# Dilated attention with a third value buffer, and its mixing moved one item back

### What is the reference?

```python
xs = x[:, global_idx, :]                       # every second token of a segment of 128: 64 tokens
qh = xs.reshape(b, n_seg, k, NUM_HEADS, HEAD_DIM)          # 16 heads of 8
scores = jnp.einsum('bsqhd,bskhd->bshqk', qh, qh) * scale
attn = jax.nn.softmax(scores, axis=-1)
seg_out = jnp.einsum('bshqk,bskhd->bsqhd', attn, qh)
...
a_denoms = a_os.sum(axis=-1)
sums = jnp.zeros((n,), o_b.dtype).at[idx_b].add(den_b)
alphas = den_b / sums[idx_b]
return jnp.zeros((n, d), o_b.dtype).at[idx_b].add(o_b * alphas[:, None])
...
x = _layernorm(x + _L2_attn_ref(x), axis=-1)
```

### Which lines change?

VB gets a third buffer, and ScalarE's value copies of item n wait for the products of item n-3 instead of n-2. VectorE handles the products of item n-3 in step n instead of those of n-2. The two operations that read the bank O (reciprocal and multiplication) now stand ahead of the maxima and differences of item n; the rest of the mixing stays behind them. Normalization and the last transposes move one item back as well.

```diff
-        VB = m.sb("VB", [P, 2, 2, 8, 2, W1])
+        VB = m.sb("VB", [P, 3, 2, 8, 2, W1])
...
-        LN_LAG, TURN_LAG = 3, 4
+        MIX_LAG, LN_LAG, TURN_LAG = 3, 4, 5
...
-                                                  VB[:, p, s, c, :, :].rearrange("k h d -> k (h d)"), start=True, stop=True)
+                                                  VB[:, i % 3, s, c, :, :].rearrange("k h d -> k (h d)"), start=True, stop=True)
...
             for n in range(NI + LN_LAG):
+                if 0 <= n - MIX_LAG < NI:
+                    i = n - MIX_LAG
+                    dve.wait_ge(o_done, i + 1)
+                    o_ps = O.rearrange("q (h d) -> q h d", h=16)
+                    nc.vector.reciprocal(rec[:, :].rearrange("q (h d) -> q h d", d=1), o_ps[:, :, HD2:W1]).then_inc(rec_done, 1)
+                    dve.wait_ge(rec_done, i + 1)
+                    nc.vector.tensor_tensor(AO[:, :, :], o_ps[:, :, 0:HD2],
+                                            rec[:, :].rearrange("q (h d) -> q h d", d=1).to_broadcast([P, 16, HD2]), ALU.mult)\
+                      .then_inc(ao_ready, 1)
                 if n < NI:
...
-                if 0 <= n - 2 < NI:
-                    i, p = n - 2, (n - 2) % 2
-                    dve.wait_ge(xtok_ready, i + 1)
+                if 0 <= n - MIX_LAG < NI:
+                    i, p = n - MIX_LAG, (n - MIX_LAG) % 2
                     if due(count := i - 1):
                         dve.wait_ge(xn_ready, count)
+                    dve.wait_ge(xtok_ready, i + 1)
                     nc.vector.bn_stats(BS[:, p, 1, :], x_tok[:, 2 * i + 1, :]).then_inc(bn_done, 1)
-                    dve.wait_ge(o_done, i + 1)
-                    o_ps = O.rearrange("q (h d) -> q h d", h=16)
-                    nc.vector.reciprocal(rec[:, :].rearrange("q (h d) -> q h d", d=1), o_ps[:, :, HD2:W1]).then_inc(rec_done, 1)
-                    dve.wait_ge(rec_done, i + 1)
-                    nc.vector.tensor_tensor(AO[:, :, :], o_ps[:, :, 0:HD2],
-                                            rec[:, :].rearrange("q (h d) -> q h d", d=1).to_broadcast([P, 16, HD2]), ALU.mult)\
-                      .then_inc(ao_ready, 1)
...
                     act_eng.wait_ge(xt_done, i + 1)
-                    if due(count := i - 1):
+                    if due(count := i - 2):
                         act_eng.wait_ge(o_done, count)
...
-                        nc.scalar.activation(VB[half, p, hp, :, hp, 0:HD2], direct, ACT.Copy)
-                        cp = nc.scalar.activation(VB[half, p, 1 - hp, :, hp, 0:HD2], moved, ACT.Copy)
+                        nc.scalar.activation(VB[half, i % 3, hp, :, hp, 0:HD2], direct, ACT.Copy)
+                        cp = nc.scalar.activation(VB[half, i % 3, 1 - hp, :, hp, 0:HD2], moved, ACT.Copy)
```

### Where does the old version spend its time?

One profiled execution on the slowest core, in us unless ns is written; L12 is line 12 of the kernel. 1 busy time (PEld: TensorE's weight loads), 2 busy tenths in 40 slices (PEclk: granted clock), 3 DMA queues, 4 the chain that ended last, 5 costly groups with the idle time before them and its releaser, 6 DMA issues. The chain is left out here.

```text
span 2101.8 us, 39932 instructions
## 1 busy us (share of the span) xinstructions
PE 1780.7 (85%) x14208; PEld 1278.7 (61%) x14208; DVE 1077.7 (51%) x3392; ACT 861.9 (41%) x1849; POOL 856.0 (41%) x1273
## 2 busy tenths in 40 slices
PE   6999999999969899999996039992777985897698
PEld 3676766676657577777775028771555652665476
DVE  4666676666637555555554003335664332253555
ACT  3656566666625343444341014334441334443221
POOL 1444444444416434444442764445444454024032
PEclk9999999999969899999996569995667996997799
DMA  7000000000030000000001122214101211000000
GB/s 279 1 2 1 2 1 2 1 1 1 1 127 0 1 2 2 2 2 2 2 2 2 52 61 59 58 36 145 46 2 20 74 62 28 1 1 1 0 18 23
DMA packets 56744, 59.18 MB, mean 28 GB/s; under 512 B 20786, under 2 KB 50771, under 8 KB 55523
## 3 DMA queue, kind: packets, MB, share of 16 engines
q1 hardware_dynamic: 48898, 40.45, 6.4%
q0 software_dynamic: 6656, 13.74, 1.9%
q10 hardware_dynamic: 1008, 2.56, 0.3%
HBM read 40.90 MB, written 23.28 MB: 31 GB/s over the span
## 5 line engine op out<-in xcount | busy, mean ns | idle before, releaser
L1554 POOL TENSOR_TENSOR att_E<-att_E,att_rec 128x256 f32<-128x256 f32 x128 | 78.4, 613 | 335.4 <-DVE att_rec L1475 335.4
L1447 DVE CUSTOM_DVE_ANT_0 att_E<-att_S,later_keys 128x128 f32<-128x128 f32 (+1 forms) x512 | 152.3, 354 | 93.8 <-PE att_S L1345 89.7
L1518 ACT ACTIVATE att_E<-att_E,att_mx 128x128 f32<-128x128 f32 (+1 forms) x512 | 189.2, 443 | 5.2 <-DVE att_mx L1447 5.2
L1134 DVE TENSOR_TENSOR ffn_H<-ffn_up_ps,ffn_G 128x704 f32<-128x704 f32 (+1 forms) x72 | 56.9, 792 | 247.2 <-ACT ffn_G L1023 241.5
L1511 ACT ACTIVATE att_PT<-att_T 128x768 f32<-128x768 f32 x128 | 103.7, 810 | 171.9 <-PE att_T L1355 171.9
L1201 POOL DMA_INDIRECT back<-ffn_YS,ffn_XG x112 | 107.2, 957 | 144.6 <-DVE ffn_YS L1149 127.0
L1849 POOL TENSOR_TENSOR att_E<-att_E,att_mx 128x512 f32<-128x512 f32 x64 | 66.7, 1042 | 176.3 <-DVE att_mx L1758 174.3
L954 PE MATMUL ffn_up_ps<-w_f_up,ffn_XGT 128*128 x368 | 131.9, 498 | 3.8 <-DVE ffn_H L1134 2.6
L1555 POOL TENSOR_TENSOR att_E<-att_E,att_rec 128x512 f32<-128x512 f32 x128 | 133.0, 1039 | 0.0
L1466 DVE COPY att_QK<-att_pj 128x512 f32<-128x512 f32 x128 | 88.5, 691 | 62.9 <-PE att_pj L1382 62.9
L1023 ACT ACTIVATE ffn_G<-ffn_up_ps 128x704 f32<-128x704 f32 (+1 forms) x72 | 48.7, 677 | 175.0 <-PE ffn_up_ps L954 175.0
(11 more groups left out here) (346 smaller groups left out, 4230.4 us busy)
## 6 DMA issues: line engine op xcount, KB each, us to landing
ffn_XG<-rows SPq DMA_DIRECT2D x112, 65.0 KB, 1.9
ffn_XS<-back SPq DMA_DIRECT2D x24, 256.0 KB, 4.9
rows<-in_f_pad SPq DMA_DIRECT2D x1, 4680.0 KB, 29.3
w_f_up<-in_f_up SPq DMA_DIRECT2D x1, 2816.0 KB, 11.8
rows<-in_f_pad SPq DMA_DIRECT2D x1, 2600.0 KB, 36.4
w_f_up<-in_f_up SPq DMA_DIRECT2D x1, 2304.0 KB, 8.3
xT_a<-in_xT SPq DMA_DIRECT2D x1, 2048.0 KB, 11.3
x_tok<-in_x_tok SPq DMA_DIRECT2D x1, 2048.0 KB, 15.7
```

Of the source, the lines that this page charges most:

```text
L1447: nc.vector.tensor_tensor_reduce(E[:, g % NE, h, cols], S[:, h, cols], hidden, 1.0, 3e38, ALU.add, ALU.min, mx[:, g % 2, h, q:q + 1]).then ...
L1518: ex = nc.scalar.activation(e, e, ACT.Exp, bias=mx[:, g % 2, h, q:q + 1], scale=-1.0)
```

### How fast was the old version?

| | before |
|---|---|
| median of 3 runs | 2105.11 us (2103.55 to 2106.91) |
| profiled execution | 2103.58 us |
| its span | 2101.8 us |
| TensorE busy | 1780.7 us, 85% of the span |
| VectorE busy | 1077.7 us |
| ScalarE busy | 861.9 us |
| GpSimd busy | 856.0 us |
| the layer with the change | about 1461 to 1579 us of the span |

### What happened to the run time?

New time over old: 0.9829, so faster.

The changed kernel takes 2070.54 us (median of 4 runs, 2066.82 to 2075.83) against 2104.44 us of the kernel before beside it: a ratio of 0.9829 with a 95% interval of 0.9801 to 0.9858 (the two medians by themselves give 0.9839), some 34 us less. 2092 us was forecast, with a range of 2085 to 2100 us.

What follows compares the result with a forecast made beforehand. The prediction took a loop through ScalarE and TensorE, 7.25 us an item, as the bound, shortened to about 6.1 us: 1.1 us over 14 items, 15 us, less 2 for the end, 13 of 2105, so 2092 us, range 2085 to 2100.

Steps and rivals of the forecast that it cites:

- The loop: ScalarE's value copies wait for products of two items before, 7.25 us an item; a third buffer makes it about 6.1 us.
- The failed step: the clock: TensorE's times over the stage taken as mostly at 1.2 GHz (granted 0.61); a fuller TensorE may be granted more.
- The sum: Over the layer's steps: 1.1 us an item over 14 items, 15 us, less 2 us at the end, 13 us.
- The higher clock's price: If TensorE is granted a higher clock in the loop, the gain is up to 20 us.
- VectorE's floor: VectorE's need per item, 7.25 us less 2.18 idled, 5.1 us, as the step's floor if TensorE's clock rises.
- The end of the pipeline: After the last scores, one more item's mixing and normalization is left: 2 us taken off the gain.
- the early reads: VectorE's early reading of the bank of products fits before the scores are done.
- The strongest way to the other side: Serial tail on VectorE and GpSimd, TensorE at lower clock throughout, loop stays 7.2 us: 2108 us; slower given 0.04.

### Why was the prediction wrong?

**Main cause of the measured outcome.** The third value buffer lets the value copies run beside transposes and products, and that brought two gains of like size: a shorter loop, and TensorE at 2.4 GHz where it had been mostly at 1.2. Against 2104.8 us before, the kernel takes 2072.2 us with the buffer alone, and 2106.7 with everything but the buffer. The kernel before, given five useless transposes an item so that TensorE's clock rose from 0.62 to 1.00, took 2082.4 us, with its layer (the third attention, the only part that was changed) down from 118.0 to 99.6 us; the changed kernel's layer is 85.6 us. Taken in this order, 18.4 us are clock and 14.0 us are the shorter loop. In the other order the loop's share is smaller: at the lower clock a step of the changed kernel is 6.08 us, against 6.9 us on average before.

**The loop, right in its mechanism and too large in its size.** The forecast was that value copies waited for the products of two items before, that a third buffer removes this wait, and that a step at the lower clock then is 6.1 to 6.2 us instead of 7.25. The wait fell from 3.2 to 4 us to 0.26, and in the stretch where the changed kernel was at 1.2 GHz its step was 6.08 us. But 7.25 us was taken for all 14 items, and it was only the longer kind of step: others took some 6.5 us, with the products in 1.11 us, and the last twelve 6.9 us on average. At the lower clock the shorter loop alone is thus worth 0.8 us a step and not 1.1.

**The failed step: the clock.** The sum took 15 us for the steps and gave back 2 for the end. Measured were 27.8 us from the first scores to the last and 4.6 us behind them. "These TensorE times are mostly at 1.2 GHz; a fuller TensorE may be granted more" stood in the prediction, but the sum priced transposes and products at 3.9 us for every item and left the higher clock to the edge of the range. The changed kernel was granted 0.85 in its steady part, the two then take 2.2 us, and the step is 4.70 us instead of 6.1. The clock belonged in the likeliest case: in the kernel before it already went up and down from step to step, the products taking 1.1 us in some and 1.9 in others. That argues, without showing it, that a small change could tip it. The Trainium skill, "TensorE: Matmul & The Clock Gate", "Part 1: The HAM clock gate (the "warmup" mystery)", says that the throttled clock, 1.2 GHz, is the default and that activity releases it to 2.4 GHz. The traces agree: the same 32 products take 1.90 us at one level and 1.11 at the other, and more work in the gaps raised the clock from 0.62 to 1.00. The same page of the Trainium skill, "A second HAM failure mode: psum-queue depth-cycling", tells of a TensorE that idles for short times between groups of matmuls, often enough that its clock goes back and forth. The clock of the kernel before does go back and forth, with gaps of 1.29 us; that these gaps are the reason isn't shown, as with the buffer alone TensorE had gaps of 1.26 us at a clock of 1.00 (1500 to 1509 us).

**The higher clock's price, wrong by itself.** "With a higher clock it is up to 20 us" doesn't follow from the prediction's own numbers: 14 steps from 7.25 us to VectorE's floor of 5.1 us are 30 us, 28 with the 2 us for the end taken off. The floor was high as well. It was read as 7.25 less the 2.18 us that VectorE idled; measured were 4.70 us in the changed kernel and 4.76 with the buffer alone, where VectorE's program is unchanged. With nothing to wait for, more of its operations start before the one ahead has ended: with the buffer alone the maxima start at 1502.55 while the statistics ahead of them run to 1502.64, where before they started 0.08 us behind them.

**The end of the pipeline, wrong in sign.** 2 us were taken off for one more item of mixing and normalization behind the last scores. Behind the last products it did cost 0.9 us: 5.8 us from their end to the layer's end before, 6.8 after. But last scores to last products are the same loop as the steady steps, and that stretch shrank from 13.6 to 8.9 us from start to start. Together the end is 4.6 us shorter.

**The mixing and the early reads, a condition and not a gain.** Moved alone, with two value buffers, they gave 2106.7 us. The forecast that the reads fit before the scores are done didn't hold: in the changed kernel they began 0.9 us behind the scores' end, since VectorE had become the engine that sets the step. The early reads matter in that the third item of lag needs them: with the reads put back behind the differences the changed kernel took 2099.9 us, and 2083.7 us when TensorE was kept at the full clock.

**The strongest way to the other side** was that TensorE would be granted the lower clock throughout and the loop stay at 7.2 us. It didn't happen in the changed kernel, but with the reads put back behind the differences it came close: a clock of 0.53, steps of 6.83 us and most of the gain lost.

### What carries over to other kernels?

Where a loop goes through TensorE and the trace shows its operations at both levels of the clock, price the loop twice, once with each set of durations. Here the first gives 6.1 us a step, and the second is set by VectorE, 5.1 us by the trace of the kernel before; 4.7 us was measured. A cheap test separates a clock from a dependence: a few unused transposes in the gap, which leave every dependence as it is. And when a wait for a buffer ends in a loop, try the buffer alone first: here a third buffer and one wait had all of the gain that the medians can tell (2072.2 against 2070.5 us).

### What did the runs show of the hardware that was not expected?

Busy share doesn't tell the clock. TensorE was busy 60.2 of 68 us (88%) at a granted 0.53 in the changed kernel with the reads of the bank put back behind the differences, and 55.4 of 72 us (77%) at 1.00 in the kernel before with five unused transposes an item. Operations at the lower clock last longer and fill the time themselves, so a high share can be the sign of the low clock. The kernel with the late reads stayed at 6.83 us a step for nine steps on end, and at 5.44 us for ten when TensorE was given five unused transposes an item. That the lower clock holds itself in such a loop would fit this, but no run shows it.

Nor does the length of the gap tell it. The kernel before had gaps of 1.29 us at a clock of 0.62; with the buffer alone the gap was 1.26 us, and the clock 0.88 over the steady part and 1.00 from 1500 to 1509 us. What makes the changed kernel fall to 1.2 GHz for two steps in the midst of equal steps, and then rise again while TensorE works without a pause, stays open: no run isolates it.
